# A two-layer ViT tower with experts on one core: a prologue in pieces, and two stage transitions written out

**Profile.** How to read it: one execution, slowest core, us unless ns; L and a number is a source line. 1 busy time by engine, 2 the same in 40 slices (tenths; PEclk the granted TensorE clock), 3 DMA queues, 4 the chain that set the end, 5 groups by cost and what they waited for, 6 DMA issues and landing times.

```text
span 616.5 us, 11948 instructions
## 1 busy us (share of the span) xinstructions
PE 526.9 (85%) x3866; PEld 439.5 (71%) x3866; DVE 376.4 (61%) x939; ACT 271.5 (44%) x628; POOL 186.0 (30%) x258
## 2 busy tenths in 40 slices
PE   2698999999998855758899999999998878479996
PEld 2576888878887643547688888888886657268885
DVE  3246545564456643257778887787777752268884
ACT  3022132222322333136677676777678651144332
POOL 2232133132332000333354355345434110132321
PEclk9598999999999995689999999999999989779999
DMA  8503313443144000000000000000000000000000
GB/s 337 208 5 157 133 53 133 159 159 128 51 161 138 2 2 0 0 1 0 2 1 2 1 0 0 0 1 0 0 0 2 1 1 1 0 0 23 15 24 20
DMA packets 8108, 29.59 MB, mean 48 GB/s; under 512 B 1872, under 2 KB 3088, under 8 KB 5776
## 3 DMA queue, kind: packets, MB, share of 16 engines
q1 hardware_dynamic: 8080, 29.23, 12.8%
HBM read 27.98 MB, written 1.25 MB: 47 GB/s over the span
## 4 chain that ended last, share of the span: by engine, by line
PE 59%; issue 17%; DVE 9%; DMA 4%; ACT 4%; POOL 3%; DVEq 1%; SPq 1%; POOLq 0%; ACTq 0%
PE score L1453 6%; PE bz L1342 5%; PE bank L1240 5%; PE bank L1241 5%; PE bank L1242 5%; PE tb L1313 4%; PE score L1295 4%; PE tb L1240 4%; DMA x_raw<-in_x_tiles 3%; PE bz L1483 3%; PE tb L1242 3%; PE tb L1241 3%; PE bz L1465 2%; PE bz L1254 1%; PE bz L1240 1%
## 5 line engine op out<-in xcount | busy, mean ns | idle before, releaser
L316 POOL TENSOR_TENSOR small<-small,half 114x1 f32<-114x1 f32 x44 | 25.2, 573 | 212.7 <-DVE small L742 185.5
L366 POOL TENSOR_TENSOR h<-h,scaled 114x256 f32 (+1 forms) x88 | 64.6, 734 | 36.3 <-ACT scaled L610 30.3
L1342 PE MATMUL bz<-ebuf 128*128 128x256 f32 x256 | 59.9, 389 | 0.2 <-DVE cb L890 0.2
L1313 PE MATMUL tb<-cst,p_exp 114*114 114x114 f32 x352 | 46.8, 279 | 12.5 <-issue 5.6
L489 ACT ACTIVATE p_exp<-sc,cst 114x608 f32<-114x608 f32 x66 | 48.1, 795 | 17.5 <-DVE sc L819 17.5
L497 ACT ACTIVATE pt<-tb 114x456 f32<-114x456 f32 x66 | 34.3, 556 | 45.2 <-PE tb L1313 45.0
L1313 PEld LDWEIGHTS tb<-cst,p_exp 114*114 114x114 f32 x352 | 38.2, 142 | 21.3 <-issue 8.1
L1342 PEld LDWEIGHTS bz<-ebuf 128*128 128x128 f32 x256 | 48.5, 195 | 6.7 <-DVE cb L890 0.4
L610 ACT ACTIVATE scaled<-bank,gl 114x256 f32<-114x256 f32 x88 | 39.1, 472 | 25.6 <-DVE gl L996 13.1
L1453 PE MATMUL score<-v,pt 114*114 114x137 f32 x352 | 48.6, 281 | 0.7 <-ACT o L583 0.7
L1453 PEld LDWEIGHTS score<-v,pt 114*114 114x114 f32 x352 | 43.8, 178 | 2.4 <-issue 1.1
(11 more groups left out here) (213 smaller groups left out, 1367.8 us busy)
## 6 DMA issues: line engine op xcount, KB each, us to landing
ebuf<-in_w_in SPq DMA_DIRECT2D x8, 1024.0 KB, 5.0
ebuf<-in_w_out SPq DMA_DIRECT2D x8, 1024.0 KB, 7.0
x_raw<-in_x_tiles SPq DMA_DIRECT2D x11, 342.0 KB, 6.9
raw<-in_w_a SPq DMA_DIRECT2D x2, 768.0 KB, 6.1
out<-h SPq DMA_DIRECT2D x10, 114.0 KB
ebuf<-in_fc SPq DMA_DIRECT2D x1, 1024.0 KB, 5.1
ebuf<-in_proj SPq DMA_DIRECT2D x1, 1024.0 KB, 7.2
raw<-in_w_c SPq DMA_DIRECT2D x1, 672.0 KB, 4.1
```

What stands on the lines that cost most here:

```text
L366: gp.tensor_tensor(h[0:R, t, :], h[0:R, t, :], scaled[0:R, e % 4, :], ALU.add).then_inc(moe_acc, 1)
L1313: last = pe.transpose(tb[g % 2][0:R, i * R:(i + 1) * R], p_exp[0:R, 4 * g + i, :], cst[0:R, CI:CI + R])
L1342: last = pe.matmul(bz[:, m * D:(m + 1) * D], ebuf[:, 0, c * D + m * P:c * D + (m + 1) * P], ebuf[:, 1, c * D:(c + 1) * D], start=(c == 0), ...
```

**Old kernel.**

| what | value |
|---|---|
| time, median of 3 runs | 623.68 us (620.81 to 625.13) |
| profiled execution | 618.25 us, span 616.5 us |
| TensorE busy (PE) | 526.9 us, 85% of the span |
| VectorE busy (DVE) | 376.4 us, 61% |
| ScalarE busy (ACT) | 271.5 us, 44% |
| GpSimd busy (POOL) | 186.0 us, 30% |
| mean granted TensorE clock | 0.939 of full |
| DMA | 29.59 MB |

**Reference program.**

```python
h = tok(x, W, b, cls_token, pos_embed)                 # patches @ W.T + b, + positions
h = concat([cls_tok, h], axis=1)                       # 38 tokens x 256
h = h + attn0(ln(h), Wq, Wk, Wv, Wo)                   # 16 heads of 16, RoPE, causal
def ffn0(x):                                           # no activation: w_in, w_out combine
    gates = softmax(top2(x @ w_gate.T))
    return sum(gates[:, e] * ((x @ w_in[e].T) @ w_out[e].T) for e in range(8))
h = h + ffn0(ln(h))
h = h + attn1(ln(h))    # q,k + bias, 8 value sets mixed by a softmax, + ln, 512-wide relu ffn
q = lambda W: sign(W) * min(round(abs(W / mean(abs(W)))), 1)
h = h + (ln(gelu(ln(h) @ q(W_fc).T)) * ln_w + ln_b) @ q(W_proj).T
```

**Patch.**

- Prologue: the patch weights arrive in three pieces and the QKV weights in two, and are split into halves piece by piece; the first patch product starts with the first piece. VectorE takes a part of the splitting of x. `combine(0)` moves into the first tile's step, so the loop of A combines expert t instead of t - 1.
- The steps of A from 8 on, the first five of C, the last ones of C and the first four of D are written out for every engine: c1 of tile 0 begins before A's last tiles are through, and D's first products stand between the last tiles' work of C. The waits that held whole stages apart are moved to the first instruction that needs them.
- The sums of absolute values for the ternary weights, and these weights, are made at other places; the column sums of the scaled `proj` use float32r instead of float32.
- The loops over the middle tiles of C (5 to 10) and D (4 to 10) keep their order.

Below is the core; VectorE, ScalarE and GpSimd have lists like TensorE's.

```diff
...
+W_PARTS = [(A_P + i * 2 * D, A_P + (i + 1) * 2 * D) for i in range(3)] + [(A_QKV + i * 3 * D, A_QKV + (i + 1) * 3 * D) for i in range(2)] + [(A_O, A_END)]
...
             sp.dma_start(x_raw[:], x_tiles[0]).then_inc(x_in, 16)
-            sp.dma_start(raw[:, A_P:A_QKV], w_a[:, A_P:A_QKV]).then_inc(wp_in, 16)
-            sp.dma_start(row[:], rows).then_inc(row_in, 16)
-            sp.dma_start(raw[:, A_QKV:A_O], w_a[:, A_QKV:A_O]).then_inc(wqkv_in, 16)
+            for i in range(3):
+                sp.dma_start(raw[:, W_PARTS[i][0]:W_PARTS[i][1]], w_a[:, W_PARTS[i][0]:W_PARTS[i][1]]).then_inc(wp_in[i], 16)
+            sp.dma_start(row[:, 0:BV], rows[:, 0:BV]).then_inc(row_in, 16)
+            for i in range(2):
+                sp.dma_start(raw[:, W_PARTS[3 + i][0]:W_PARTS[3 + i][1]],
+                             w_a[:, W_PARTS[3 + i][0]:W_PARTS[3 + i][1]]).then_inc(wqkv_in[i], 16)
             sp.dma_start(cst[:], consts).then_inc(cst_in, 16)
...
             load_expert(0)
-            sp.dma_start(wq[:], wqv).then_inc(wqv_in, 16)
-            sp.wait_ge(wa_hi, 3)
-            sp.wait_ge(wa_lo, 3)
+            sp.dma_start(row[:, BV:RW], rows[:, BV:RW]).then_inc(rest_in, 16)
+            sp.wait_ge(wa_hi, 6)
+            sp.wait_ge(wa_lo, 6)
             sp.dma_start(raw[:, 0:C_F], w_c[:, 0:C_F]).then_inc(wc_in, 16)
             sp.dma_start(raw[:, C_R1S:SPLIT], w_c[:, C_R1:C_R2]).then_inc(wc_in, 16)
             sp.dma_start(wf[:], w_c[:, C_F:C_R1]).then_inc(wc_in, 16)
+            sp.dma_start(wq[:], wqv).then_inc(wqv_in, 16)
...
+            sp.dma_start(ebuf[:, 1, :], proj).then_inc(proj_in, 16)
...
+            for (a, b), s in zip(W_PARTS, wp_in + wqkv_in + [wo_in]):
...
+            def tern_sum(i):
+                act.wait_ge((fc_in, proj_in)[i], 16)
+                act.wait_ge(wc_split, 2 * E)
+                since(act, tern, i)
                 act.activation(absw, ebuf[:, i, :], ACT.Abs, accum_out=th[:, i:i + 1]).then_inc(tern, 1)
...
+            a1_q(0)
+            softmax_exp(0)
+            expert_hi(0)
+            a1_pt(0, (0, 2))
+            a1_x(1)
+            a2_o(0)
+            a1_v(1)
+            a1_q(1)
+            expert_hi(1)
+            with act.Fori(2, E) as t:
+                a_step(t)
...
+            a1_x(8)
+            softmax_exp(7, (0, 1, 2))
+            a1_pt(7, (0, 2))
+            a1_v(8)
+            a1_q(8, (0, 1))
+            a1_x(9)
+            a2_o(7)
+            softmax_exp(8, (0, 1, 2))
+            a1_pt(8, (0, 2))
+            tern_sum(0)
+            a1_q(9, (0,))
+            tern_sum(1)
+            a1_q(9, (1,))
+            a1_v(9)
+            a1_x(10)
+            a2_o(8)
+            softmax_exp(9, (0, 1, 2))
+            a1_pt(9, (0, 2))
+            c1_x(0)
+            a1_q(10, (0, 1))
+            c1_gate(0)
+            a1_v(10)
+            a2_o(9)
+            softmax_exp(10, (0, 1, 2))
+            a1_pt(10, (0, 2))
+            c1_scale(0, (0, 1, 2, 3, 4))
+            a2_o(10)
+            c1_scale(0, (5, 6))
+            c1_x(1)
+            c1_scale(0, (7,))
+            c1_gate(1)
+            c1_scale(1, (0, 1))
...
+            def weights_lo(i):
+                a, b = W_PARTS[i]
+                dve.wait_ge(wa_hi, i + 1)
+                V.tensor_tensor(wa[:, 1, a:b], raw[:, a:b], wa[:, 0, a:b].bitcast(F32), ALU.subtract).then_inc(wa_lo, 1)
+
+            dve.wait_ge(x_split, 1)
+            V.tensor_tensor(xs[:, 1, :], x_raw[:], xs[:, 0, :].bitcast(F32), ALU.subtract).then_inc(x_split, 1)
+            for i in range(3):
+                weights_lo(i)
             dve.wait_ge(row_in, 16)
             V.tensor_tensor(row[0:R, TOK:TOK + D], row[0:R, TOK:TOK + D], row[0:R, POS:POS + D], ALU.add).then_inc(table, 1)
...
+            a1_moments(0)
+            weights_lo(3)
             a1_normed(0)
+            weights_lo(4)
             a1_x(0)
-            weights_lo(2, A_O, A_END)
...
+                    if zero(t) and c % 2 == 0:
+                        pe.wait_ge(wa_lo, c // 2 + 1)
...
             pe.wait_ge(init, 7)
-            pe.wait_ge(wa_lo, 1)
             a1_patch(0)
             pe.wait_ge(cst_in, 16)
             a1_x(0)
-            pe.wait_ge(wa_lo, 2)
-            a1_qkv(0)
-            a1_qkT(0)
+            pe.wait_ge(wa_lo, 5)
+            a1_qk(0)
+            a1_v(0)
+            combine(0, 0, (0, 1, 2, 3))
+            a1_qT(0)
+            a1_kT(0)
+            combine(0, 0, (4, 5, 6, 7))
+            pe.wait_ge(table, 3)
+            scores(0, True)
+            combine(0, 1)
...
+            def a_step(t):
                 scores(t - 1, True)
-                if isinstance(t, int) and t == 2:
-                    prep_qv()
                 a1_x(t)
-                if isinstance(t, int) and t == 2:
-                    pe.wait_ge(prep, 5)
-                if expert:
-                    combine(t - 1, 0)
-                a1_qkv(t)
-                turn_p(t - 1, (res0, t - 1))
-                if expert:
-                    combine(t - 1, 1)
+                combine(t, 0)
+                a1_qk(t)
+                a1_v(t)
+                a1_turn(t - 1)
+                combine(t, 1)
                 a2_pv(t - 1)
-                a1_qkT(t)
-                if more:
-                    a1_patch(t + 1)
+                a1_qT(t)
+                a1_kT(t)
+                a1_patch(t + 1)
                 a2_wo(t - 1)
 
-            a_step(1, True)
-            a_step(2, True)
-            with pe.Fori(3, E + 1) as t:
-                a_step(t, True)
-            a_step(E + 1, False)
-            a_step(E + 2, False, False)
-            scores(T - 1, True)
-            turn_p(T - 1, (res0, T - 1))
-            a2_pv(T - 1)
-            a2_wo(T - 1)
-            pe.wait_ge(res0, T)
+            a1_turn(0)
+            a1_x(1)
+            a2_pv(0)
+            a1_qk(1)
+            a1_v(1)
+            combine(1, 0)
+            a1_qT(1)
+            a1_kT(1)
+            combine(1, 1)
+            a1_patch(2)
+            prep_qv()
+            pe.wait_ge(wa_lo, 6)
+            a2_wo(0)
+            pe.wait_ge(prep, 5)
+            with pe.Fori(2, E) as t:
+                a_step(t)
 
 
             def c1_x(t):
+                if zero(t):
+                    pe.wait_ge(tA["lo"], T)
+                elif isinstance(t, int):
+                    pe.wait_ge(gate_step, GS * (t - 1) + 1)
                 turn(t1, bk[0][:, 0:2 * R], xn, n1["normed"], t)
 
             def c1_gate(t):
+                if zero(t):
+                    pe.wait_ge(wc_split, 2 * E)
                 pe.wait_ge(t1["lo"], t + 1)
                 product(bk[0][0:R, 256:256 + E], xth[0], xtl[0], wc, C_G, E, (0, E)).then_inc(gate_mm, 1)
 
             def c1_moe(t, pairs):
+                if zero(t):
+                    pe.wait_ge(we_lo, E)
+                    pe.wait_ge(k_ready, 2 * T)
+                    pe.wait_ge(v0_ready, T)
                 for p in pairs:
                     since(pe, moe_scaled, E * t + 2 * (p - 1))
...
                 pe.wait_ge(pw_ready, 2 * HC)
                 for c in range(HC):
-                    pe.matmul(tb[0][0:R, 0:D], ones[:, 0:R], pw_h[c].bitcast(F32), start=(c == 0), stop=False)
-                    last = pe.matmul(tb[0][0:R, 0:D], ones[:, 0:R], pw_l[:, c, :].bitcast(F32), start=False, stop=(c == HC - 1))
+                    pe.matmul(tb[0][0:R, 0:D], ones_r[:], pw_h[c], start=(c == 0), stop=False)
+                    last = pe.matmul(tb[0][0:R, 0:D], ones_r[:], pw_l[:, c, :], start=False, stop=(c == HC - 1))
                 last.then_inc(tern_mm, 1)
...
+            scores(7, True)
+            a1_x(8)
+            a1_qk(8)
+            a1_patch(9)
+            a1_turn(7, (0, 1, 2, 3))
+            a1_qT(8)
+            a1_kT(8)
+            a2_pv(7)
+            a1_x(9)
+            a1_v(8)
+            scores(8, True)
+            a2_wo(7)
+            a1_qk(9)
+            a1_patch(10)
+            a1_turn(8, (0, 1, 2, 3))
+            a1_qT(9)
+            a1_kT(9)
+            a2_pv(8)
+            a1_x(10)
+            a1_v(9)
+            scores(9, True)
+            a2_wo(8)
+            a1_qk(10)
+            a1_turn(9, (0, 1, 2, 3))
+            a1_v(10)
+            c1_x(0)
+            a1_qT(10)
+            a1_kT(10)
+            a2_pv(9)
+            c1_gate(0)
+            scores(10, True)
+            c1_moe(0, (0,))
+            a2_wo(9)
+            a1_turn(10, (0, 1))
+            c1_x(1)
+            a1_turn(10, (2, 3))
+            a2_pv(10)
+            c1_moe(0, (1, 2, 3))
+            a2_wo(10)
+            c1_gate(1)
+            c1_moe(1, (0,))
+            tern_sums()
+            c1_moe(1, (1,))
+            c2_x(0)
+            c1_x(2)
+            c1_moe(1, (2,))
+            c2_qk(0)
+            c2_qT(0)
+            c2_kT(0)
+            c1_moe(1, (3,))
+            c2_scores(0)
+            c1_gate(2)
+            c2_v(0)
+            c1_moe(2, (0,))
```

(331 more changed lines are left out.)

1070 lines of the change are left out of this document (707 added, 363 removed).

**After the run.** The kernel now needs 10.0% less time.

The changed kernel takes 560.95 us, median of 4 runs (560.32 to 561.75), beside 622.44 us for the kernel before on the same chip: a ratio of 0.8996 (95% interval 0.8957 to 0.9035), faster. Its profiled execution took 560.32 us, span 558.5 us; that of the kernel before had a span of 616.5 us, so the two traces differ by 58.0 us.

The account below looks back on a forecast made before the run. The prediction took TensorE to bound the kernel wherever a pipeline is full. Gains of 27 (A to C), 16 (C to D), 8 (prologue) and 1 (column sums) made 52 us: 623.7 - 52 = about 572 us, 8 in 10 between 552 and 594.

Parts of the forecast that it names:

- The bound: TensorE bounds full pipelines; busy time times granted clock is its work; some 94 us lost in prologue and two transitions.
- A to C: Transition at 200 to 300 us: independent tiles beneath one-tile chains give 27 of 42 lost us back.
- C to D: Transition at 480 to 560 us: independent tiles beneath one-tile chains give 16 of 27 lost us back.
- The 11 us that it kept back for late operands: Between stages C and D: loss expected to remain because each engine in a hand-written list stops at its first late operand.
- The column sums: A small part of their work leaves TensorE's path, a gain of 1 to 2 us, entered as 1.
- The prologue: Start, 0 to 60 us: weight pieces give perhaps 4 us, first expert beneath first tile another 4; 8 us together.
- its two terms (16 and 1): The forecast's 16 us for the transition from C to D and 1 us for the column sums.

**Why the prediction was nearly right, and where its sum was off.**

The main cause is what was forecast. The kernel gained 61.5 us (622.44 to 560.95 us), most of it because TensorE's holes at the two changes of stage, and the low clock beside them, were filled with work of the next stage. In the traces TensorE's idle time fell by 38.0 us and its busy time by 20.0 us, while busy time times granted clock stayed (494.8 and 495.2 us). With the work of the next stage moved back behind the stage before, the kernel took 575.85 us (A and C apart) and 579.97 us (C and D apart), 14.9 and 19.0 us more; in the traces the stretch around that change of stage grew by 16.4 and by 20.9 us. Together that is 37.3 of the 58.0 us between the traces, if the two add up; the kernel with both at once was not run. Of the rest, 11.8 us are chores taken out of a chain, 4.8 us about what shorter column sums save, and 3.6 us the start.

Point by point:

- **The bound and the size of what was to be had.** The forecast took busy time times granted clock as TensorE's real work and read 42 and 27 us as lost in the two transitions; its rows give 43 and 28. The idea held, and so did the claim that the clock returns with the holes closed: from A to C it rose from 0.84 to 1.00. The measure is rough by a few us: over the stretch from A to C (223.8 to 327.4 us before the change) it gives 64.8 us of work before and 68.2 after, for nearly the same matmuls.
- **A to C, forecast 27 us back, measured 28.2.** The size was right; the reason was not complete, and that the number fits is in part luck. The forecast spoke only of independent tiles placed under a chain. That is 16.4 us. The other 11.8 us came from shortening the chain: chores for the last stage (the sums and thresholds of the ternary weights, and VectorE passes of 1.28 and 2.35 us) had stood between the steps of the first tile of C. With A and C apart and these chores put back, the stretch took 104.7 us, beside 91.8 without them and 103.6 before the change, and the kernel 587.1 us.
- **C to D, forecast 16 us back, measured 25.7.** This is the term that was mis-sized most. D's work beneath C is 20.9 us of it: without it the stretch took 95.1 us in place of 74.2. The forecast took the loss as 27 us, from a window of 480 to 560 us; the whole stretch, 453 to 553 us, lost 30.8 (99.8 - 76.65 x 0.90). The 11 us that it kept back for late operands were a guess that no row carried, and came out by luck: the changed stretch still loses 11.1 (74.2 - 66.40 x 0.95), 7.8 us of it holes. The other 4.8 us agree with the column sums, which lie in this stretch and had a term of their own.
- **The column sums, forecast 1 to 2 us.** They took 6.9 us in float32 and 1.9 in float32r. With float32 put back, this stretch took 77.0 us in place of 74.2, and in place of 71.9 in two other kernels with float32r sums, in which the clock stayed at 1.00 behind them as it did with float32. So the sums were worth 5.0 us at the same clock and 2.8 us in the changed kernel's own trace, where the clock fell to 0.80; the term was too small. The kernel with float32 took 561.05 us, only 0.1 us more by the medians. Its executions had a higher mean clock (0.983 to 0.995, beside 0.975 to 0.987); why is not shown.
- **The prologue, forecast 8 us, measured 3.6** (all of stage A up to the last tile's scores, one expert's shift taken out; up to 5.8 going by other kernels with the same start). The first matmul started 3.6 us earlier, nearly as forecast, and at the first tile's scores the lead was 9.5 us, an early half of an expert counted in. It was lost at tile 1, which the forecast had not followed: TensorE stopped there for 1.93 and 2.05 us and the clock was 0.72 from 33 to 45 us. VectorE had other work when tile 1 needed it; with those ten short operations moved behind, tile 1's scores started about 2 us earlier. VectorE's norm there also took 1.41 us beside GpSimd's split, for 0.41 alone. And the loop of A became 0.4 us per step slower (19.7 for 19.3 us), about 2 us over five steps. The forecast had not looked at the loop, as its order was unchanged; but the x tile now lay ready (before, GpSimd waited 1.37 us for it in the step looked at), and GpSimd's cast ran at the same time as VectorE's norm. With the cast held back the step took 19.3 us again. That kernel took 558.07 us; of its lead only the 2 us of the loop are shown to come from this.

The errors partly cancelled. In the traces C to D gave 8.7 us more than its two terms (16 and 1), A to C 1.2 more, and the start 4.4 less; with 0.5 us from the unchanged loops the traces differ by 58.0 us, where 52 were forecast. The medians differ by 61.5, because the profiled execution of the kernel before (618.25 us) was 4.2 us faster than its median, and that of the changed kernel 0.6 us. The forecast of 572 us came out 11 us above the measured 560.95, inside its range of 552 to 594.

**What to carry to other kernels.**

Where a pipeline fills or drains, price it as span minus busy time times granted clock, and expect most of that back if the next stage has independent work and no other engine is full. Before placing work under such a chain, look for chores of later stages that stand inside it on any engine: here they were 12 of 28 us. And after an edit that only moves loads or experts, read one step of the unchanged loop again; a transfer that lands sooner can start another engine at a worse moment. Read the granted clock before a few us between two traces are put down to an edit: one stretch of the same instructions took 15.2 us here at a clock of 1.00 and 17.4 us at 0.80.

**What the runs showed of the hardware.**

VectorE's `tensor_scalar` from SBUF to SBUF (114x256 float32) took 0.41 us alone and 0.82 us when GpSimd's 0.75 us cast had started 0.08 us before it; it ended 0.15 us after the cast. Begun 0.37 us into a 1.62 us `tensor_tensor` of GpSimd's it took 1.41 us and ended 0.16 us after that. The Trainium skill, page "SBUF — State Buffer", section "Who interferes with whom", says that the two engines share a port pair, which a `tensor_scalar` can take in a two-port mode, and that the one which issues first holds it for its whole instruction while the other blocks. The trace agrees that the later one waits until the other is through; that it then ends after 0.15 us, and not after its full 0.41 us, is what these two cases show, and why is open.

TensorE's granted clock in one stretch differed between traces of kernels whose matmuls there are the same. From the last product of tile 9 in stage C to the first transposes of tile 1 in D the clock was 0.80 in three traces, and the stretch took 17.4 us; it was 1.00 in two others, and the stretch took 15.2 us.
